# A graph layer's edge loop: target rows picked by TensorE for two tiles of three, two scatter tables, slot zeroing moved

**Profile.** How to read it: one execution, slowest core, us unless ns; L and a number is a source line. 1 busy time by engine, 2 the same in 40 slices (tenths; PEclk the granted TensorE clock), 3 DMA queues, 4 the chain that set the end, 5 groups by cost and what they waited for, 6 DMA issues and landing times.

```text
span 3961.9 us, 39470 instructions
## 1 busy us (share of the span) xinstructions
PE 2386.7 (60%) x12372; PEld 1917.5 (48%) x12373; DVE 2313.9 (58%) x4660; ACT 1361.1 (34%) x2102; POOL 960.1 (24%) x987
## 2 busy tenths in 40 slices
PE   7545555466500000033788988885887378787899
PEld 4333333354300000023788887884574245566798
DVE  4777788876444444435787676665674623666332
ACT  0444556653011111110665454553361201134110
POOL 0556567710266677611000000001000000000000
PEclk9666676877755555575899999997889598897899
DMA  8666666652466666611676465555000000100211
GB/s 267 207 216 220 213 198 194 197 142 89 121 185 190 191 192 193 193 44 33 239 264 210 150 208 180 189 193 179 13 13 0 38 28 10 60 13 25 72 72 43
DMA packets 117559, 543.00 MB, mean 137 GB/s; under 512 B 31195, under 2 KB 31451, under 8 KB 112220
## 3 DMA queue, kind: packets, MB, share of 16 engines
q0 software_dynamic: 65920, 264.29, 22.9%
q1 hardware_dynamic: 50088, 262.32, 19.3%
q10 hardware_dynamic: 1386, 14.06, 1.1%
HBM read 486.31 MB, written 54.26 MB: 136 GB/s over the span
## 4 chain that ended last, share of the span: by engine, by line
PE 40%; issue 30%; DVE 12%; DMA 11%; POOL 4%; ACT 3%; DVEq 0%; SPq 0%; POOLq 0%; ACTq 0%
PE PS L656 8%; PE PS L903 6%; DMA logits<-lgr,key 6%; PE PS L808 5%; PE PS L823 4%; PE PS L711 4%; DMA WB<-dst_rows,idx 3%; PE PS L810 2%; PE PS L826 2%; PE PS L697 1%; POOL logits L562 1%; DVE WB L1340 1%; DVE PS L1338 1%; POOL WB L551 1%; PE PS L764 1%
## 5 line engine op out<-in xcount | busy, mean ns | idle before, releaser
L625 PE MATMUL PS<-O 128*125 128x512 bf16 (+9 forms) x1727 | 368.6, 383 | 341.0 <-ACT O L1009 341.0
L697 PE MATMUL PS<-ident,W 125*125 125x125 f32 x650 | 114.2, 314 | 755.6 <-issue 684.4
L625 PEld LDWEIGHTS PS<-O 128*125 128x125 bf16 x1727 | 254.2, 186 | 455.5 <-issue 384.3
L697 PEld LDWEIGHTS PS<-ident,W 125*125 125x125 f32 x650 | 96.6, 216 | 770.9 <-issue 715.7
L808 PE MATMUL PS<-urowsT,w1s 128*128 128x384 f32 (+2 forms) x1164 | 373.6, 384 | 86.3 <-issue 65.4
L656 PE MATMUL PS<-WB,XT 128*125 128x384 f32 (+1 forms) x1120 | 377.5, 500 | 15.2 <-DMA WB<-in_L_gnn_Wos 13.1
L562 POOL DMA_INDIRECT logits<-lgr,key x314 | 313.4, 998 | 273.0 <-DMA logits<-lgr,key 180.0
L551 POOL DMA_INDIRECT WB<-src_rows,idx x314 | 304.6, 970 | 295.4 <-DMA dst_rows<-O 200.3
L1354 DVE TENSOR_TENSOR PS<-WB,PS 128x776 f32<-128x776 f32 x157 | 152.5, 971 | 357.9 <-ACT PS L1020 357.8
L823 PE MATMUL PS<-hid,w2s 128*128 128x384 f32 (+2 forms) x1152 | 339.7, 363 | 0.5 <-DVE hid L1668 0.5
L810 PE MATMUL PS<-urowsT,w1s 128*128 128x192 f32 (+2 forms) x1164 | 305.4, 262 | 0.0
(11 more groups left out here) (243 smaller groups left out, 4794.9 us busy)
## 6 DMA issues: line engine op xcount, KB each, us to landing
XN<-in_L_ffn_w SPq DMA_DIRECT2D x98, 769.0 KB, 4.4
PB<-in_L_ffn_w SPq DMA_DIRECT2D x97, 768.0 KB, 5.7
logits<-NEG ACTq DMA_DIRECT2D x9, 1367.2 KB
WB<-logits SPq DMA_DIRECT2D x5, 2187.5 KB
slot_rows<-NEG SPq DMA_DIRECT2D x13, 768.0 KB, 6.2
slot_outs<-NEG SPq DMA_DIRECT2D x12, 768.0 KB, 6.1
C<-in_L_ffn_expert_w SPq DMA_DIRECT2D x8, 1152.0 KB, 5.3
NEG<-in_L_ffn_expert_w SPq DMA_DIRECT2D x8, 1152.0 KB, 5.9
```

Source lines behind the costliest of these rows:

```text
L625: mm = pe.matmul(PSz[0:R, a:b], oh[:, slot, 1, c * R:(c + 1) * R], oh[:, slot, 0, a - c * N:b - c * N], start=(first and fresh), stop=last ...
L697: tr = pe.transpose(PSz[0:R, 1024 * (1 + s % 2) + b * P:1024 * (1 + s % 2) + b * P + R], src[:, b * R:(b + 1) * R], ident[0:R, 0:R])
```

**Starting point.**

| | us |
|---|---|
| median of 3 runs | 3961.51 (3955.55 to 3961.7) |
| the profiled execution's own time | 3963.64 |
| its span in the trace | 3961.9 |

**Task.**

```python
fs = (x @ Ws + bs).reshape(-1, H, D)
fd = (x @ Wd + bd).reshape(-1, H, D)
e = jax.nn.leaky_relu(fs[src] + fd[dst], 0.2)
logits = jnp.einsum('ehd,hd->eh', e, attn)
m = jax.ops.segment_max(logits, dst, num_segments=N)
ex = jnp.exp(logits - m[dst])
denom = jax.ops.segment_sum(ex, dst, num_segments=N)
alpha = ex / denom[dst]
out = jax.ops.segment_sum(alpha[:, :, None] * fs[src], dst, num_segments=N)
```

**Change tried.** In the second layer two tiles of three no longer gather their target rows. The target table is split into a rounded part (`high`, by ScalarE) and a rest (`low`, by VectorE), both in SBUF. TensorE turns the target numbers, broadcasts those of a tile to 125 partitions, VectorE compares them with the node numbers (`turned_onehot`), and 20 matmuls (2 halves x 5 node tiles x 2 parts) pick the rows into PSUM. Every third tile still comes by gather and ScalarE copy. `zw` has three buffers of two banks where it had four; the two banks left over take the broadcasts. Scatters of even and odd tiles go to two tables, each with its own semaphore, and the attention takes the maximum of both; these tables now start at a very low value. The zeroing of the slot tables is issued by GpSimd after the first layer's loop, from a blank stretch of SBUF.

```diff
+        other1 = nc.dram_tensor("other1", [N * N, 1], F32, kind="Internal").ap()
+        tables1 = [logits1, other1]
...
+        with ExitStack() as early:
+
+
+            early.enter_context(nc.sbuf_tensor("rows_space", [P, 12 * GW], F32))
+            ohT = early.enter_context(nc.sbuf_tensor("ohT", [P, 2, T, P], F32R))
+            early.enter_context(nc.sbuf_tensor("rest_space", [P, 2 * 6144 - 12 * GW - 2 * T * P], F32))
+            low = early.enter_context(nc.sbuf_tensor("low", [P, T, 1024], F32R))
+            high = early.enter_context(nc.sbuf_tensor("high", [P, T, 2 * ZW], F32R))
...
-        zw = [PSz[:, 1024 * b:1024 * b + GW] for b in range(4)]
+        zw = [PS[:, 2 * b:2 * b + 2, 0:ZW] for b in range(3)]
+        attx = XTz[:, 1152:1152 + 2 * ZW]
...
-                    for side in range(2):
-                        linear_weights(2 * g + side)
+                    linear_weights(2)
+                    sp.wait_ge(s_zslots, SLOTS0)
+                    linear_weights(3)
...
                 if g == 0:
-
-
-                    zeros = NEG[:, :, :].rearrange("p t n -> p (t n)")
-                    zeroed = 0
-                    for table, units in ((slot_rows, NU + 1), (slot_outs, NU)):
-                        flat = table.rearrange("(a p b) d -> a p (b d)", a=units, p=P)
-                        for a in range(units):
-                            zeroed += 1
-                            sp.wait_ge(s_sc, 16 * 3 * zeroed)
-                            sp.dma_start(flat[a], zeros[:, 0:SU * D]).then_inc(s_zslots, 16)
-                sp.wait_ge(s_sc, 16 * ET * (g + 1))
-                if g == 0:
+                    sp.wait_ge(s_sc, 16 * ET)
                     for t in range(T):
                         if t >= 2:
                             sp.wait_ge(s_lm, 8 * (t - 1))
                         tile = logits8.rearrange("(t p n) h -> t p n h", t=T, p=R)[t]
                         in_two(lambda a, b: ltile[a:b, t % 2], lambda a, b: tile[a:b], s_lt[t % 2])
                 else:
-                    tiles = logits1.rearrange("(t p n) h -> p t (n h)", t=T, p=R)
-                    in_two(lambda a, b: ltile1[a:b], lambda a, b: tiles[a:b], s_lt[1])
+                    for k, table in enumerate(tables1):
+                        sp.wait_ge(s_alt[k], 16 * ((ET + 1 - k) // 2))
+                        tiles = table.rearrange("(t p n) h -> p t (n h)", t=T, p=R)
+                        in_two(lambda a, b: ltile1[a:b, k], lambda a, b: tiles[a:b], s_lt[1])
...
+            def second_gathers(i):
+
+                u = i % EU
+                pool.indirect_dma_start(
+                    out=gs[u], out_offset=None, in_=src_rows,
+                    in_offset=bass.IndirectOffsetOnAxis(ap=idx[:, i, 0:1], axis=0)).then_inc(s_gat[u], 16)
+                if i % 3 == 0:
+                    pool.indirect_dma_start(
+                        out=gd[i // 3 % 4], out_offset=None, in_=dst_rows,
+                        in_offset=bass.IndirectOffsetOnAxis(ap=idx[:, i, 1:2], axis=0)).then_inc(s_gd[i // 3 % 4], 16)
+
             def scatter(i, g):
 
                 pool.wait_ge(s_lg, ET * g + i + 1)
-                wait(pool, s_sc, 16 * (ET * g + i))
+                if g == 0:
+                    wait(pool, s_sc, 16 * i)
+                    table, done = logits8, s_sc
+                else:
+                    wait(pool, s_alt[i % 2], 16 * (i // 2))
+                    table, done = tables1[i % 2], s_alt[i % 2]
                 pool.indirect_dma_start(
-                    out=tables[g], out_offset=bass.IndirectOffsetOnAxis(ap=key[:, i:i + 1], axis=0),
-                    in_=lgr[:, i % EU, 0:HEADS[g]["h"]], in_offset=None).then_inc(s_sc, 16)
+                    out=table, out_offset=bass.IndirectOffsetOnAxis(ap=key[:, i:i + 1], axis=0),
+                    in_=lgr[:, i % EU, 0:HEADS[g]["h"]], in_offset=None).then_inc(done, 16)
...
+            pool.wait_ge(s_blank, 1)
+            pool.wait_ge(s_lm, 8)
+            for table, units in ((slot_rows, NU + 1), (slot_outs, NU)):
+                flat = table.rearrange("(a p b) d -> a p (b d)", a=units, p=P)
+                for a in range(units):
+                    pool.dma_start(flat[a], blank).then_inc(s_zslots, 16)
...
+            def pick_targets():
+
+                turned = [i for i in range(ET) if i % 3]
+
+                def broadcast(k):
+                    i = turned[k]
+                    rows = min(P, ET - i // P * P)
+                    wait(pe, s_tt, k - 1)
+                    pe.matmul(PS[0:R, 6 + k % 2, 0:P], ident[0:rows, i % P:i % P + 1].to_broadcast([rows, R]),
+                              idT[0:rows, i // P, :], start=True, stop=True).then_inc(s_tb, 1)
+
+                pe.wait_ge(s_line, 2 * T * 4)
+                pe.transpose(PS[:, 7, 0:P], idf[:, 1, 0:P], ident[:])
+                pe.transpose(PS[0:ET - P, 7, P:2 * P], idf[:, 1, P:ET], ident[:]).then_inc(s_idt, 1)
+                pe.wait_ge(s_idc, 1)
+                broadcast(0)
+                broadcast(1)
+                pe.wait_ge(s_fl, T)
+                for k, i in enumerate(turned):
+                    pe.wait_ge(s_tt, k + 1)
+                    wait(pe, s_lg, ET + i - 2 if i > 2 else 0)
+                    for half in range(2):
+                        for b in range(T):
+                            for part, table in enumerate((high, low)):
+                                mm = pe.matmul(zw[i % 3][:, half, :], ohT[0:R, k % 2, b, :],
+                                               table[0:R, b, half * ZW:(half + 1) * ZW],
+                                               start=b == 0 and part == 0, stop=b == T - 1 and part == 1)
+                    mm.then_inc(s_zp, 1)
+                    if k + 2 < len(turned):
+                        broadcast(k + 2)
...
@@ -943,6 +1014,8 @@
                 linear(2 * g + 1)
                 if g == 0:
                     count_edges()
+                else:
+                    pick_targets()
...
+                def second_edges():
+                    act.wait_ge(s_idt, 1)
+                    act.copy(idT[:, 0, :], PS[:, 7, 0:P])
+                    act.copy(idT[0:ET - P, 1, :], PS[0:ET - P, 7, P:2 * P]).then_inc(s_idc, 1)
+                    for t in range(T):
+                        act.wait_ge(s_frow, T * 3 + t + 1)
+                        act.copy(high[0:R, t, :], O[0:R, t, 0:2 * ZW]).then_inc(s_fh, 1)
+                    for n, i in enumerate(range(0, ET, 3)):
+                        act.wait_ge(s_gd[n % 4], 16 * (n // 4 + 1))
+                        wait(act, s_lg, ET + i - 2 if i > 2 else 0)
+                        act.copy(zw[i % 3], gd[n % 4][:, 0:2 * ZW].rearrange("p (a c) -> p a c", a=2))\
+                           .then_inc(s_gc, 1)
...
-                def whole_sum(i, u):
+                def halves(ap):
+                    return ap.rearrange("p (a c) -> p a c", a=2)
+
+                def add(i):
+                    u = i % EU
+                    dve.wait_ge(s_gat[u], 32 * (ER + (u < ET % EU)) + 16 * (i // EU + 1))
+                    if i % 3:
+                        dve.wait_ge(s_zp, i - i // 3)
+                    else:
+                        dve.wait_ge(s_gc, 2 * ET + i // 3 + 1)
+                    dve.tensor_tensor(zw[i % 3], halves(gs[u][:, 0:2 * ZW]), zw[i % 3], ALU.add).then_inc(s_z, 1)
+
+                def whole_sum(i):
+                    u = i % EU
                     dve.wait_ge(s_z, 2 * ET + i + 1)
-                    dve.scalar_tensor_tensor(out=gs[u][:, 0:D], in0=zw[u % 4][:, 0:D], scalar=0.0, in1=attn,
-                                             op0=ALU.max, op1=ALU.mult, accum_out=dots[:, u, 0:1]).then_inc(s_hd, 1)
+                    dve.scalar_tensor_tensor(out=halves(gs[u][:, 0:2 * ZW]), in0=zw[i % 3], scalar=0.0,
+                                             in1=halves(attx), op0=ALU.max, op1=ALU.mult,
+                                             accum_out=dots[:, u, 0:1]).then_inc(s_hd, 1)
+
+                def turned_onehot(k):
+                    dve.wait_ge(s_tb, k + 1)
+                    wait(dve, s_zp, k - 1)
+                    dve.tensor_tensor(ohT[0:R, k % 2], PS[0:R, 6 + k % 2, 0:P].unsqueeze(1).to_broadcast([R, T, P]),
+                                      node[:].unsqueeze(2).to_broadcast([R, T, P]), ALU.is_equal).then_inc(s_tt, 1)
+
+                def second_edges():
+                    dve.memset(attx[:, D:2 * ZW], 0.0)
+                    link(dve.tensor_copy(attx[:, 0:D], attn))
+                    dve.wait_ge(s_tab, 32 * 4 * T)
+                    for t in range(T):
+                        dve.wait_ge(s_fh, t + 1)
+                        dve.tensor_tensor(low[0:R, t, 0:2 * ZW], O[0:R, t, 0:2 * ZW], high[0:R, t, :].bitcast(F32),
+                                          ALU.subtract).then_inc(s_fl, 1)
+                    turned_onehot(0)
+                    turned_onehot(1)
+                    for i in range(ET):
```

(138 more changed lines are left out.)

**Effect.** New time over old: 1.098, so slower.

The changed kernel takes 4348.19 us (median of 8 runs, 4345.57 to 4350.33) against 3960.05 us before (8 runs, the three of the table among them), a ratio of 1.098 (95% interval 1.0968 to 1.0992): 388 us slower.

The account below looks back on a forecast made before the run. The prediction took GpSimd and the scatter-after-scatter wait to bound the loop before, alternating TensorE and VectorE after. Its terms, 3961 + 345 - 60 + 10, gave 4256 us; it forecast 4245, range 4090 to 4390.

Parts of the forecast that it names:

- lockstep between TensorE and VectorE: Second layer's edge loop: with three PSUM buffers, fills and VectorE's steps alternate; 6.3 us a tile at clock 0.7, +345 us.
- The way in which the forecast could have failed: Second layer's edge loop: fills overlap VectorE's steps, GpSimd's 3 us sets the loop; about 3740 us; faster given 0.08.
- The mis-sized term: Second layer's edge loop: a fill of 20 matmuls of 386 columns takes 3.5 us at full clock, 5.0 at 0.7.
- The guess of 0.7: TensorE's clock in the second layer's edge loop, taken from bursts at about half load that ran at 0.62 to 0.69.
- the forecast for full clock: Second layer's edge loop: three tiles cost 15.9 us, 5.3 a tile; whole kernel about 4100 us.
- the lockstep at full clock: Second layer's edge loop: TensorE and VectorE alternating at full clock add 190 us.
- the clock's share: Second layer's edge loop: clock 0.7 instead of full makes the added time 345 us instead of 190.
- The zeroing's credit: First layer's loop: moving the slot zeroing out saves 60 us over 75 tiles; it should mostly hide beneath the first attention.
- splitting and turning the tables and the maximum of two: Table preparation and attention: splitting and turning tables and one more max per attention unit add 10 us.

**Why the prediction was right, and where its size was off.**

The forecast was 4245 us in a range of 4090 to 4390; 4348 us were measured. (The forecast's own terms add up to 4256; it gives no term for the 11 us between.)

1. Main cause, forecast and shown: lockstep between TensorE and VectorE. A fill is the 20 matmuls that pick a tile's target rows into a PSUM buffer; a finish is VectorE's last instruction on a tile, which frees the buffer. With three buffers the fill of tile i needs the finish of tile i-3, which VectorE does last in the step ahead of tile i, and tile i's step begins by waiting for the fill. A tile of the second layer went from 4.1 to 6.83 us, and the stretch from its linears to its attention grew by 407 us. In the changed kernel with nothing but VectorE's order altered, so that a tile is finished in its own step, a tile took 3.0 us and the kernel 3759.6 us, 0.9505 of the kernel before the change. So the picking by TensorE, the two scatter tables and the three buffers don't cost that time by themselves: in that run all three are there. What cost it is that VectorE frees a buffer two steps late, directly and through the low clock that the turns bring (point 4); out of lockstep the granted clock was 1.00.

2. The way in which the forecast could have failed, fills that overlap VectorE after all, so that GpSimd sets the loop, was given 3740 us. It did not happen in the change, but the run in which VectorE finishes a tile in its own step is that case, at 3760 us, with the bound that was named for it: GpSimd's issues, 78 per 100 us, seven to three tiles.

3. The mis-sized term: a fill was put at 5.0 us, from 3.5 us at full clock and a granted clock of 0.7. In the changed kernel the two fills of three tiles took 6.50 and 5.33 us, 5.9 in the mean, though the mean clock in the loop was 0.75, above the assumed one; with the clock held at 1.00 by extra matmuls a fill took 3.79 us. The lines of the chain of waits (start, duration, matmuls), two of the changed kernel and one of that with the extra matmuls:

```profile
1504.02 6.50 PE PS L734 x20
1513.39 5.33 PE PS L734 x20
```

```profile
1405.61 3.79 PE PS L734 x20
```

With the handovers VectorE waited 6.15 us per fill, where the forecast's terms give 5.2 (a fill of 5.0, and 0.2 of its 3.0 us for a step with handovers). The guess of 0.7 came from windows of another loop, at a like load; that it came near was in part luck, since the mean clock doesn't size a fill. Windows of the changed kernel inside two fills and the wait between (columns: stretch, us, then PE, PEld, DVE, ACT, POOL, clock, DMA share, GB/s):

```profile
1504.20:1509.90 5.70, 5.70 (x18) 5.70 (x19) 0.00 (x0) 0.00 (x0) 1.91 (x2) 0.50 0.53 141
1509.90:1513.30 3.40, 0.82 (x5) 0.63 (x4) 2.64 (x5) 0.00 (x0) 0.00 (x0) 0.98 0.00 0
1513.80:1516.70 2.90, 2.90 (x10) 2.90 (x10) 0.00 (x0) 0.00 (x0) 2.29 (x3) 0.50 0.17 24
1516.90:1518.50 1.60, 1.60 (x11) 1.60 (x10) 0.00 (x0) 0.00 (x0) 0.13 (x1) 1.00 0.87 252
```

The first fill runs at 0.50, that is 1.2 GHz, nearly from end to end; the second starts at 0.50 and ends at 1.00, 2.4 GHz. In the wait between them, where TensorE is busy 0.82 of 3.4 us, the granted clock is 0.98, and the next fill starts at half again. The mean over the loop counts such waits; the fills get nothing from them. For three tiles, two waits of 6.15 us, two steps of 2.64 us, a copy with its handovers of 1.0 us and a step of 1.9 us make 20.5 us, the measured 20.48; with 5.0 us a fill the forecast had 18.9. The Trainium skill, "TensorE: Matmul & The Clock Gate", section "HAM oscillation — how this bites in real kernels", tells of a loop in which every burst of matmuls, after a DMA wait, starts cold, that is at the lower clock; here the waits are for VectorE, and the trace agrees, with 0.50 at the start of both fills and 1.00 at the end of the second.

4. That the clock, and not only the order, made it this slow is shown too: with 14 or 30 extra matmuls behind each fill the clock stayed at 1.00, three tiles took 16.2 us instead of 20.5 (the forecast for full clock was 15.9), and the kernel took 4101 us. That is the lockstep without the low clock. From the end of the linears to the attention the kernel before takes 687 us, the run with the extra matmuls 884 and the changed kernel 1094: the lockstep at full clock costs 197 us, where the forecast had 190, and the low clock 211 more, where it had 155. So it is the clock's share that was put too small.

5. The zeroing's credit was right: -60 us forecast, -54.5 us in the changed kernel's trace, -50 us for the whole kernel (3906.7 against 3956.6) with the zeroing moved alone. In that run the linears of the second layer started 57.3 us earlier, and the first mixture took 8.9 us more.

6. Not foreseen: 31.6 us in the first mixture, whose code the change does not touch. TensorE's waits there that end in its own issue, that is, in nothing else that the profile shows (us in total, times, longest us), before:

```profile
PE PS L808 <- issue: 65.4, 7, 11.8
...
PE PS L790 <- issue: 2.7, 2, 1.4
```

After:

```profile
PE PS L879 <- issue: 78.7, 7, 18.0
...
PE PS L861 <- issue: 15.1, 6, 3.1
```

TensorE issues late at the starts of the units, 93.8 us in all instead of 68.1; that is 26 of the 31.6 us. In the changed kernel with VectorE's order altered the mixture took 900 us (95.1 us of such waits), in the one with the extra matmuls 866 (66.0), though that one executes the most instructions (48299, the changed kernel 43811, the kernel before 39470). So the amount of code doesn't decide. Nor are these waits all of it: in the kernel before with the zeroing moved alone the mixture took 876 us with 67.5 us of them. What decides was not tried and stays open.

The sum, in the terms of the forecast: loop 407 us instead of 345, splitting and turning the tables and the maximum of two about 1 instead of 10 (the stretches ahead of the loop's first add and from the attention to the mixture are as long as before, within 0.7 us), zeroing -54.5 instead of -60, mixture 31.6 instead of 0.

**What to carry to other kernels.**

Before work moves to another engine, write down for each buffer which instruction frees it and where that stands in the consumer's program order: with n buffers and a consumer that frees a buffer n-1 steps later (here three and two), producer and consumer take turns, and every cost of the producer lands on the path. A lag between instructions that once hid a handover (here two tiles, with four buffers and a 0.81 us producer) has to shrink when the buffers get fewer or the producer slower. Size matmuls that come in bursts by the spacing at the clock of the burst, not by the mean granted clock of a window that also holds the waits.

**What the runs showed of the hardware.**

More matmuls can make a kernel faster: with TensorE 96% busy instead of 60%, VectorE waited 4.03 instead of 6.15 us for the same 20 matmuls of 386 columns, and the kernel took 4101 instead of 4348 us (33 us of that difference lie in the first mixture).

TensorE's waits for its own issue at the starts of a loop's units changed by 26 us (68.1 to 93.8) between programs in which that loop is the same; the cause is open.
